# Mask products of a cross-attention kernel: two parts stacked on the rows, half the columns

### What does this kernel compute?

```python
# layer 0 (stage B): one mask (128 x 120) for all sequences
scores = jnp.einsum('bhqd,bhkd->bhqk', q, k) / jnp.sqrt(jnp.asarray(DEPTH, q.dtype))
scores = scores + mask * NEG                        # NEG = -1e9
weights = jax.nn.softmax(scores, axis=-1)
out = jnp.einsum('bhqk,bhkd->bhqd', weights, v)
...
# layer 1 (stage E): one mask (128 x 120) for each sequence
logits = jnp.einsum('btnd,bfnd->bnft', k, q) + bias
weights = jax.nn.softmax(logits, axis=-1)
attn = jnp.einsum('bnft,btnd->bfnd', weights, v)
```

### Which lines change?

The two parts of the mask are put on the rows of one operand: rows 0 to 63 hold the large part and rows 64 to 127 the small part of the same 64 queries. One product with a stacked, scaled identity (`ident_parts`, 128 x 64, repeated four times) then writes 64 queries of four heads, 256 columns; two products, one for each half of the queries, fill the bank. To have each half of the queries on both halves of the partitions, the masks are loaded twice (`mask1_twice`, `mask0_twice`). `mask_parts` runs once for each half of the queries, in steps 4 and 6, each time over 128 x 480 elements; a column of multipliers (`parts_of`) makes rows 0 to 63 yield the large part again and rows 64 to 127 the small part.

```diff
-        ident_big = sb("ident_big", [128, 128], F16)
-        ident_small = sb("ident_small", [128, 128], F16)
+        ident_parts = sb("ident_parts", [128, SEG], F16)
...
+        mask0_twice = sb("mask0_twice", [128, 2, S2])
+        mask0_rest = sb("mask0_rest", [128, 2, S2])
+        mask1_twice = sb("mask1_twice", [128, 2, NB, S2])
+        parts_of = sb("parts_of", [128, 2])
...
-                reach(sp, s_mp, 2 * n)
                 if n:
                     sp.wait_ge(s_masked, 4 * (E_END[n - 1] + 1))
                 sp.dma_start(mask1[:], mask1_d[bass.ds(n * NB, NB)].rearrange("b o t m -> t (b o) m")).then_inc(s_mask1, 16)
+                reach(sp, s_mp, 2 * n)
+                for q in range(2):
+                    for r0 in (0, SEG):
+                        sp.dma_start(mask1_twice[r0:r0 + SEG, q],
+                                     mask1_d[bass.ds(n * NB, NB)].rearrange("b o t m -> t (b o) m")[SEG * q:SEG * q + SEG])\
+                            .then_inc(s_mask1b, 16)
...
+                (mask0_twice[0:SEG], mask0_d[0, 0].rearrange("(q t) m -> t q m", q=2)),
+                (mask0_twice[SEG:128], mask0_d[0, 0].rearrange("(q t) m -> t q m", q=2)),
...
-                for part, scaled in enumerate((ident_big, ident_small)):
-                    pe.matmul(r, mp0[:, part, :] if st == "B" else mp1[:, n % 2, part, b, :],
-                              scaled[:].unsqueeze(1).to_broadcast([128, NQ, 128]),
-                              start=part == 0, stop=False, skip_group_check=True)
+                for q in range(2):
+                    pe.matmul(r[:, :, SEG * q:SEG * q + SEG], mp0[:, q, :] if st == "B" else mp1[:, n % 2, q, b, :],
+                              ident_parts[:].unsqueeze(1).to_broadcast([128, NQ, SEG]),
+                              start=q == 0, stop=False, skip_group_check=True)
...
-            act.activation(ident_big[:], ident[:], ACT.Copy, scale=BIG).then_inc(s_setup_act, 1)
-            act.activation(ident_small[:], ident[:], ACT.Copy, scale=SMALL).then_inc(s_setup_act, 1)
+            act.activation(ident_parts[0:SEG], ident[0:SEG, 0:SEG], ACT.Copy, scale=BIG).then_inc(s_setup_act, 1)
+            act.activation(ident_parts[SEG:128], ident[SEG:128, SEG:128], ACT.Copy, scale=SMALL).then_inc(s_setup_act, 1)
...
-            def mask_parts(n):
-
-                pool.wait_ge(s_mask1, 16 * (n + 1))
+            def mask_parts(n, q):
+
+                pool.wait_ge(s_parts_of, 1)
+                pool.wait_ge(s_mask1b, 64 * (n + 1))
                 if n >= 2:
                     pool.wait_ge(s_st, 4 * (E_END[n - 2] + 1))
-                big, small = mp1[:, n % 2, 0], mp1[:, n % 2, 1]
-                pool.tensor_scalar(big, mask1[:], 1.0 / BIG, F16_LOW, ALU.mult, ALU.max).then_inc(s_mpt, 1)
-                pool.wait_ge(s_mpt, 3 * n + 1)
-                pool.tensor_scalar(mrest[:], big, BIG, None, ALU.mult).then_inc(s_mpt, 1)
-                pool.wait_ge(s_mpt, 3 * n + 2)
-                pool.tensor_tensor(mrest[:], mask1[:], mrest[:], ALU.subtract).then_inc(s_mpt, 1)
-                pool.wait_ge(s_mpt, 3 * n + 3)
-                pool.tensor_scalar(small, mrest[:], 1.0 / SMALL, F16_LOW, ALU.mult, ALU.max).then_inc(s_mp, 2)
+                done = 6 * n + 3 * q
+                part, mask = mp1[:, n % 2, q], mask1_twice[:, q]
+                pool.tensor_scalar(part, mask, 1.0 / BIG, F16_LOW, ALU.mult, ALU.max).then_inc(s_mpt, 1)
+                pool.wait_ge(s_mpt, done + 1)
+                pool.tensor_scalar(mrest[:], part, parts_of[:, 0:1], None, ALU.mult).then_inc(s_mpt, 1)
+                pool.wait_ge(s_mpt, done + 2)
+                pool.tensor_tensor(mrest[:], mask, mrest[:], ALU.subtract).then_inc(s_mpt, 1)
+                pool.wait_ge(s_mpt, done + 3)
+                pool.tensor_scalar(part, mrest[:], parts_of[:, 1:2], F16_LOW, ALU.mult, ALU.max).then_inc(s_mp, 1)
...
-                if p == 4 and group_at(i, 2) is not None:
-                    mask_parts(group_at(i, 2))
+                if p in (4, 6) and group_at(i, 2) is not None:
+                    mask_parts(group_at(i, 2), p // 2 - 2)
...
+            dve.memset(parts_of[0:SEG, 0:1], 0.0)
+            dve.memset(parts_of[SEG:128, 0:1], BIG)
+            dve.memset(parts_of[0:SEG, 1:2], 1.0 / BIG)
+            dve.memset(parts_of[SEG:128, 1:2], 1.0 / SMALL).then_inc(s_parts_of, 1)
...
-            step(dve.tensor_scalar(mp0[:, 0, :], mask0[:], 1.0 / BIG, F16_LOW, ALU.mult, ALU.max))
-            step(dve.scalar_tensor_tensor(out=mask0_rest[:], in0=mp0[:, 0, :], scalar=-BIG, in1=mask0[:], op0=ALU.mult, op1=ALU.add))
-            step(dve.tensor_scalar(mp0[:, 1, :], mask0_rest[:], 1.0 / SMALL, F16_LOW, ALU.mult, ALU.max))
+            step(dve.tensor_scalar(mask0_twice[:], mask0_twice[:], NEG, None, ALU.mult))
+            step(dve.tensor_scalar(mp0[:], mask0_twice[:], 1.0 / BIG, F16_LOW, ALU.mult, ALU.max))
+            step(dve.scalar_tensor_tensor(out=mask0_rest[:], in0=mp0[:], scalar=-BIG, in1=mask0_twice[:], op0=ALU.mult, op1=ALU.add))
+            step(dve.tensor_scalar(mp0[SEG:128], mask0_rest[SEG:128], 1.0 / SMALL, F16_LOW, ALU.mult, ALU.max))
```

More of the change, by code:

```diff
@@ L157, in decoder @@
         mrest = sb("mrest", [128, NB, S2])
-        mask0_rest = sb("mask0_rest", [128, S2])
+        mask0_twice = sb("mask0_twice", [128, 2, S2])
+        mask0_rest = sb("mask0_rest", [128, 2, S2])
+        mask1_twice = sb("mask1_twice", [128, 2, NB, S2])
+        parts_of = sb("parts_of", [128, 2])
         causal = sb("causal", [128, 128])
@@ L270, in decoder @@
         s_pv, s_pv_ev, s_oT = sem("s_pv"), sem("s_pv_ev"), sem("s_oT")
-        s_mp, s_mpt, s_zero = sem("s_mp"), sem("s_mpt"), sem("s_zero")
+        s_mp, s_mpt, s_zero, s_mask1b = sem("s_mp"), sem("s_mpt"), sem("s_zero"), sem("s_mask1b")
+        s_parts_of = sem("s_parts_of")
         s_rz, s_rzt, s_yo = sem("s_rz"), sem("s_rzt"), sem("s_yo")
@@ L403, in _ @@
             sp.wait_ge(s_yout_free, 16 * (NG + 1))
-        n_const = 16 * 14
-        N_SETUP = 16
+        n_const = 16 * 16
+        N_SETUP = 17
         @block.tensor
```

### What did one profiled run look like?

The page is one execution under the profiler, slowest core; times in us unless marked ns, Lnnn a source line. Parts: engine busy times, 40 slices in busy tenths (PEclk is TensorE's granted clock), DMA queues, the critical chain, the costliest instruction groups (busy, mean ns, idle before and its releaser), DMA issues.

```text
span 1753.5 us, 35483 instructions
## 1 busy us (share of the span) xinstructions
PE 1381.6 (79%) x13578; PEld 909.3 (52%) x13578; DVE 1035.3 (59%) x2595; ACT 778.1 (44%) x1431; POOL 619.7 (35%) x1179
## 2 busy tenths in 40 slices
PE   3675778878898788888888888978898888988564
PEld 2443445555565455555565565655565555665432
DVE  3443456465666666666766667666666666656353
ACT  2322444544455444644455444643555445534131
POOL 3413232253234523354334523353233533243321
PEclk9666889998999899998999899998999899999565
DMA  4001000000000000000000000000000000000000
GB/s 124 1 14 33 7 1 13 18 1 1 13 13 7 1 13 7 19 1 1 13 19 7 2 13 7 19 1 1 14 18 7 1 1 7 13 1 19 1 7 7
DMA packets 34295, 20.56 MB, mean 12 GB/s; under 512 B 14416, under 2 KB 34000, under 8 KB 34128
## 3 DMA queue, kind: packets, MB, share of 16 engines
q1 hardware_dynamic: 31712, 17.38, 3.6%
q10 hardware_dynamic: 2416, 0.91, 0.2%
HBM read 16.18 MB, written 2.10 MB: 10 GB/s over the span
## 4 chain that ended last, share of the span: by engine, by line
PE 32%; DVE 15%; issue 15%; POOL 8%; ACT 5%; DVEq 0%; POOLq 0%; ACTq 0%
PE pR L475 6%; DVE sc L1174 4%; PE pY L624 3%; PE pR L521 3%; DVE smax L1184 3%; POOL Pq L991 2%; ACT P L824 2%; PE pO L543 1%; PE pA L650 1%; PE pR L662 1%; PE pO L534 1%; PE pA L651 1%; PE pA L652 1%; PE pM L449 1%; PE pO L593 1%
## 5 line engine op out<-in xcount | busy, mean ns | idle before, releaser
L824 ACT ACTIVATE P<-pR 120x512 f32<-120x512 f32 (+1 forms) x384 | 208.4, 594 | 361.8 <-PE pR L521 361.1
L1012 POOL TENSOR_TENSOR rstd<-ve,half 128x1 f32<-128x1 f32 x96 | 54.8, 570 | 602.1 <-DVE ve L1261 602.1
L1184 DVE TENSOR_REDUCE smax<-sc 128x8 f32<-128x960 f32 (+1 forms) x192 | 224.5, 1169 | 2.1 <-issue 0.6
L624 PE MATMUL pY<-w,ffn_buf 128*128 128x128 f32 (+1 forms) x1536 | 219.3, 287 | 8.2 <-DVE ffn_buf L1337 6.2
L1174 DVE TENSOR_TENSOR sc<-pR,mask 128x480 f32<-128x480 f32 x256 | 155.3, 647 | 98.4 <-PE pR L490 53.6
L624 PEld LDWEIGHTS pY<-w,ffn_buf 128*128 128x128 f32 (+1 forms) x1536 | 193.8, 197 | 18.1 <-issue 9.0
L953 POOL TENSOR_SCALAR split<-qk 128x128 f16<-128x128 f32 (+1 forms) x288 | 89.8, 337 | 231.3 <-ACT vaug L799 135.3
L1174 DVE TENSOR_TENSOR sc<-pR,causal 128x512 f32<-128x512 f32 x128 | 82.1, 683 | 88.2 <-POOL Pq L991 53.3
L475 PE MATMUL pR<-ident_big,mp 128*120 128x512 f16 x256 | 108.0, 422 | 31.2 <-DVE sc L1174 31.1
L809 ACT ACTIVATE splitT<-pM 128x1024 f16<-128x1024 f16 x96 | 98.7, 1029 | 75.9 <-PE pM L462 75.8
L534 PE MATMUL pO<-P,vaug 120*32 120x128 f32 (+1 forms) x3072 | 119.7, 304 | 9.0 <-ACT P L824 8.9
(11 more groups left out here) (257 smaller groups left out, 2984.3 us busy)
## 6 DMA issues: line engine op xcount, KB each, us to landing
x0T<-in_xT SPq DMA_DIRECT2D x8, 256.0 KB, 2.9
x<-in_x SPq DMA_DIRECT2D x8, 256.0 KB, 3.2
out<-yout SPq DMA_DIRECT2D x8, 256.0 KB, 2.3
ctxBT<-in_ctxT SPq DMA_DIRECT2D x8, 240.0 KB, 2.8
ctxET<-in_ctxT SPq DMA_DIRECT2D x8, 240.0 KB, 2.6
mask<-in_mask SPq DMA_DIRECT2D x8, 240.0 KB, 2.7
ffn_buf<-in_w SPq DMA_DIRECT2D x1, 1408.0 KB, 9.1
ffn_buf<-in_v SPq DMA_DIRECT2D x1, 1408.0 KB, 9.1
```

The lines of the kernel that those rows point to most:

```text
L624: last = pe.matmul(pY[:, 128 * b:128 * b + 128], Hh[0:m, c % 4, 128 * b:128 * b + 128], w2[0:m, e, q, :], start=(q == 0 and b == 0), stop= ...
L824: act.activation(P[0:mw(st), j, :, :], bank_of("T", k, j)[0:mw(st), :].rearrange("p (g c) -> p g c", g=NQ), ACT.Exp).then_inc(s_exp, 1)
L1184: dve.tensor_reduce(smax[:, u % 2, js, :], sc[:, js, :, 0:mw(st)], AX.X, ALU.max).then_inc(s_max, 1)
```

### How long did it take before?

| what | value |
|---|---|
| time, median of 3 runs | 1769.96 us (1767.21 to 1770.49) |
| profiled execution, its own time | 1755.68 us |
| its span | 1753.5 us |
| TensorE matmul busy | 1381.6 us, 79% |
| TensorE weight load busy | 909.3 us, 52% |
| VectorE busy | 1035.3 us, 59% |
| ScalarE busy | 778.1 us, 44% |
| GpSimd busy | 619.7 us, 35% |
| granted TensorE clock, mean | 0.9 of full speed |

### What was predicted before the run?

The prediction took TensorE, at 79% of the span and working in fixed order, as nearest to a limit. Its sum was 1770 - 35 (kept saving) + 8 (GpSimd rounds) + 1 (setup) = 1744 us, range 1722 to 1764.

### What happened to the run time?

Change in run time: -1.3%.

| what | before | after |
|---|---|---|
| median time | 1769.52 us (4 runs, 1767.21 to 1770.49) | 1751.19 us (4 runs, 1743.89 to 1751.79) |
| ratio | | 0.9869 (95% interval 0.9845 to 0.9893) |
| profiled execution, its own time | 1755.68 us | 1751.56 us |
| its span | 1753.5 us | 1749.8 us |

The kernel got 18 us faster, 1.3%. The profiled execution of the kernel before (1755.68 us) was faster than its four timed runs, and its granted clock (0.90) was higher than the means of its later runs (0.889 to 0.895), so the two profiles differ by only 4 us in time and by too much in clock; they show where time went, but not how much. Two repeats on other occasions gave ratios of 0.991 (0.9888 to 0.9933) and 0.9909 (0.9875 to 0.9943), 14 and 16 us.

What follows compares the result with a forecast made beforehand.

Steps and rivals of the forecast that it cites:

- 55 us less work on TensorE, nearly all on the path: Mask products on TensorE: same 512 products with half the columns, 55 us less work, nearly all on the path.
- 35 of the 55 us are kept: TensorE's saving: 35 of 55 us reach the kernel's time, since VectorE is only 59% busy and chained through the same steps.
- the clock, which the prediction named as a possible loss: TensorE's granted clock, 0.95 in busy stretches: more idle time may lower it; no time was given.
- the prediction's 20 us for waits: The part of 55 us beyond the 35 kept: TensorE would wait for VectorE's banks, ScalarE's exponentials and the statistics instead.
- 8 us for the second round of GpSimd: Mask parts on GpSimd: second rounds add 53 us of work, mostly hidden in idle time; 1 us charged per added round.
- The other way that the prediction feared: Added GpSimd rounds stand whole before a slot's split: 53 us lost, 35 back, about 1789 us; slower given 0.07.
- 1 us for setup: Setup before the kernel's main work: more of it costs about 1 us.

### Why the prediction held, and which term of it was off

The forecast was 1744 us, 26 us faster; the kernel took 1751.19 us, 18 us faster, inside the range of 1722 to 1764 us. The main cause of the gain is that the mask products hold TensorE, the busiest engine, for 54.5 us less (153.5 to 99.0 us). Of these 14 to 18 us arrived. The main cause why it was less than forecast is TensorE's clock: on one chip its mean fell from 0.892 to 0.874, and when work put into TensorE's waits held it up, 31 us arrived instead of 14 to 18.

- **55 us less work on TensorE, nearly all on the path.** Right in size: 54.5 us. The mask products' share of the chain that ended last went from 6% to 3% of the span.
- **35 of the 55 us are kept.** This is the term that was mis-sized: as the kernel stands about 15 to 19 us are kept (14 to 18 net, 1 for the setup, and nothing that shows for GpSimd). With it went the clock, which the prediction named as a possible loss but gave no time. With 8 throw-away products of 256 columns put into each of two waits of TensorE, 32 times each, the clock stood at 0.91 to 0.92 in both kernels, and the changed kernel took 1731.4 us where the one before took 1762.1: 31 us net, about 38 with the rounds' 6 us and the setup's 1 us added. So 35 was about right where the clock is held up, and the other 17 us of the 54.5 stay away even then, as the prediction's 20 us for waits said. Left to itself the clock took some 13 to 17 us of it back: the plain kernels are 14 to 18 us apart. That is a difference between chips and occasions, and some 5 us of it may be room that the products found in waits, so 10 to 20 us is what it supports.
- **That it is the clock, and not the chip.** On one chip the changed kernel took 1750.8 us and with the throw-away products, 55 us *more* work on the busiest engine, 1731.5 us. With the products the granted clock between 600 and 1200 us was 0.96 to 0.97 where the changed kernel beside it had 0.91 to 0.94, and one line of the experts' first products took 150.90 us where it took 157.85. What lowered the clock is not shown. Two waits of TensorE got longer with the change, for the output of stage A's norm (`xa`) by 6.2 us and for a bank before the mask products by 6.4 us, but its idle time in all grew by only 9 us, from 372 to 381 us, and with all mask products left out it was 384 us and the clock lower still (0.852). So it may be the longer waits or the smaller number of columns itself; no run separates the two. The Trainium skill, TensorE: Matmul & The Clock Gate, section "A second HAM failure mode: psum-queue depth-cycling", tells of a kernel whose short idle times between groups of products made the clock swing between its two levels; this case agrees in so far as work put into such waits raised the mean clock from 0.874 to 0.911. By the Trainium skill, TensorE: Matmul & The Clock Gate, section "Terms", time at the lower level costs half of itself; from the means on one chip that time is about 380 and 440 us, so an estimate by it is 30 us, and the runs support 10 to 20 us.
- **8 us for the second round of GpSimd.** With the round left out the kernel as it stands took 1754.9 us, no less than the 1750.8 to 1755.7 us with it: the round costs nothing that can be seen. These are times of different chips; beside the kernel before on its own chip the kernel without the round was only 5 us faster, so some 10 us either way can hide. With the clock held up the round costs 5.8 us on one chip (1731.5 to 1725.6 us). The mechanism, rounds of 6.7 us directly in front of a slot's split, is in the trace; the charge was near the price at a held clock and too much without it. The other way that the prediction feared, the rounds standing whole in the way (53 us), did not come true.
- **1 us for setup.** TensorE's first wait for the setup grew from 6.3 to 7.0 us, as charged.

That the sum came within 7 us is in part luck: too much kept and too much charged for GpSimd partly offset each other. Without the 8 us the forecast would have been 1736 us, 15 us off.

What stays open: with the remaining mask products left out as well the kernel took 1709.2 us, 42 us less, although the clock fell once more. The second 256 columns of each bank returned more than twice what the first did, and a loss by the clock of 10 to 20 us for each 55 us of columns doesn't show there. That run also dropped 512 whole products with their weight loads, so its return can't be laid to columns alone. And which of the added waits lowers the clock, if they do, was not tried one by one.

### What carries over to other kernels?

Where TensorE is the busiest engine but still waits in small pieces, price a saving of columns twice: once as work, and once by what the clock does, for a lower clock made other products slower here too. The check is cheap: compare the mean clock over several runs, and the busy time of products that the change doesn't touch, in more than one group of them, since here three lines got 2.9% slower and the largest group did not. And where the clock is what takes a gain back, throw-away products in front of waits that are sure to come can win it back, as they did in the changed kernel (1750.8 to 1731.5 us) but not in the kernel before.

### What did the runs show of the hardware?

Adding work to the busiest engine made a kernel faster: 512 products of 256 columns, 55 us of columns at 2.4 GHz, put into waits brought 19.4 us on one chip. In the kernel before they cost and brought nothing (ratio 1.0009), though its clock rose from about 0.895 to 0.919 as well.

One kernel's time follows its clock from run to run. Of 18 runs of the kernel before on one chip the fastest, 1750.4 us, had a mean clock of 0.904 and the slowest, 1776.0 us, one of 0.890; a straight line through all 18 gives 11 us for 0.01 of clock (correlation -0.79). On two other occasions 11 and 9 runs give 7 us for 0.01, less closely in the second (correlations -0.76 and -0.46). Which of the two drives the other, such a line can't say.
